# A conv/attention kernel: the first slab of each layer staged in two parts, other slabs' moves and the loads reordered

**Profile.** How to read it: one execution, slowest core, us unless ns; L and a number is a source line. 1 busy time by engine, 2 the same in 40 slices (tenths; PEclk the granted TensorE clock), 3 DMA queues, 4 the chain that set the end, 5 groups by cost and what they waited for, 6 DMA issues and landing times. The chain is left out here.

```text
span 463.5 us, 13999 instructions; the slowest of 8 cores (458.2 to 463.5 us)
## 1 busy us (share of the span) xinstructions
PE 377.9 (82%) x5074; PEld 335.1 (72%) x5074; DVE 296.8 (64%) x1317; ACT 194.0 (42%) x606; POOL 186.8 (40%) x392
## 2 busy tenths in 40 slices
PE   0359695668599999649879999759999996999996
PEld 0349595267488999339769999438889885889885
DVE  4737787543367766961456766966777764677774
ACT  1524346127265555435267555446315773111110
POOL 4122000004367757201145556515555543555773
PEclk9997888669979999759989999758999995999998
DMA  6497920032322200003323200000000000000011
GB/s 163 137 210 126 250 44 0 0 73 58 82 64 50 49 16 0 2 10 67 79 61 78 55 15 1 1 0 6 4 4 6 3 4 4 4 3 5 21 30 29
DMA packets 16469, 21.01 MB, mean 45 GB/s; under 512 B 9584, under 2 KB 10624, under 8 KB 16368
## 3 DMA queue, kind: packets, MB, share of 16 engines
q1 hardware_dynamic: 14560, 13.50, 13.0%
q0 software_dynamic: 1408, 5.83, 5.2%
q10 hardware_dynamic: 432, 0.78, 0.6%
HBM read 7.72 MB, written 0.79 MB: 18 GB/s over the span
## 5 line engine op out<-in xcount | busy, mean ns | idle before, releaser
L764 PE MATMUL bank<-fronts,w_part 112*128 112x32 bf16 x2298 | 112.1, 182 | 8.7 <-DVE fronts L1428 4.6
L544 POOL TENSOR_TENSOR below<-fronts 112x64 f32<-112x64 f32 x260 | 75.6, 291 | 77.2 <-DVE fronts L1409 56.7
L764 PEld LDWEIGHTS bank<-fronts,w_part 112*128 112x128 bf16 x2298 | 88.6, 98 | 24.3 <-issue 3.2
L678 PE MATMUL bank<-w_conv,taps 128*128 128x288 f32 x504 | 79.4, 304 | 8.6 <-ACT v_ring L939 8.4
L787 PE MATMUL bank<-fronts,w_part 112*128 112x64 bf16 (+1 forms) x1155 | 81.6, 199 | 0.0
L678 PEld LDWEIGHTS bank<-w_conv,taps 128*128 128x128 f32 x504 | 72.3, 193 | 10.2 <-ACT v_ring L939 9.0
L1409 DVE TENSOR_TENSOR fronts<-bank,below 112x32 f32<-112x32 f32 x514 | 73.4, 183 | 7.2 <-PE bank L764 3.3
L476 POOL TENSOR_TENSOR qk_lo<-qk_now,qk_hi 128x384 fp32r<-128x384 f32 x30 | 32.7, 1090 | 81.2 <-ACT v_ring L939 75.2
L787 PEld LDWEIGHTS bank<-fronts,w_part 112*128 112x128 bf16 x1155 | 53.8, 99 | 0.0
L804 PE MATMUL bank<-fronts,one_part 112*128 112x128 bf16 (+3 forms) x195 | 44.0, 233 | 0.8 <-ACTq L1029 0.5
L937 ACT CAST qk_hi<-bank 128x192 fp32r<-128x192 f32 x64 | 21.2, 331 | 47.8 <-PE bank L685 33.1
(11 more groups left out here) (184 smaller groups left out, 670.1 us busy)
## 6 DMA issues: line engine op xcount, KB each, us to landing
taps<-xm SPq DMA_DIRECT2D x21, 160.0 KB, 2.4
taps<-xh SPq DMA_DIRECT2D x35, 80.0 KB, 2.2
raw<-in_taps POOLq DMA_DIRECT2D x2, 720.0 KB, 8.4
raw<-in_raw_small POOLq DMA_DIRECT2D x2, 720.0 KB, 8.9
taps_c<-taps SPq DMA_DIRECT2D x34, 40.0 KB, 2.0
taps<-xm SPq DMA_DIRECT2D x21, 63.0 KB, 6.7
taps_c<-taps SPq DMA_DIRECT2D x34, 36.0 KB, 2.0
raw<-in_taps POOLq DMA_DIRECT2D x2, 576.0 KB, 8.2
```

The source lines that it names most:

```text
L544: pool.tensor_tensor(below[0:SPAN, s % BELOWS, at:, :], fronts[0:SPAN, s, at:2, 1:1 + U], upper(s, at, 2 - at)[:, :, 1:1 + U], ALU.subtrac ...
L678: pe.matmul(ps_qkv[b % 2][:, 0:3 * CQ], pass_pixels(p, o % SLOTS, b), w_conv[l][:, p, :], start=(p == 0), stop=False)
L764: mm = pe.matmul(out, w_part[part][0:SPAN, 3 * way + du, :], front[:, :, du:du + U], start=first and du == 0, stop=last and du == 2, skip_ ...
```

**Timings so far.**

| what | us |
|---|---|
| time, median of 3 runs | 463.9 (461.95 to 464.18) |
| the profiled execution's own time | 465.38 |
| its span, slowest core (core 4) | 463.5 |
| spans of the 8 cores | 458.2 to 463.5 |
| busy: TensorE, VectorE, ScalarE, GpSimd | 377.9, 296.8, 194.0, 186.8 |
| attention: last VectorE operation of the norm, then first conv matmul | starts at 16.70, starts at 20.16 |
| layer 1: TensorE idle before the first conv matmul | 4.17, until 97.72 |
| layer 1: VectorE's split of slab 0 (64x640), and its shifted copies (128x630) | 0.88, and 0.49 and 0.48 |
| layer 1: ScalarE's two copies of slab 0 after it (32x640) | 0.72 for the last |
| layer 2: TensorE busy in 220 to 228 us, and in 228 to 236 us | 5.74, and 4.79 |

**Computes.**

```python
def _gn(v, G=16, eps=1e-05):
    B_, C_, H_, W_ = v.shape
    g = v.reshape(B_, G, C_ // G, H_, W_)
    m = jnp.mean(g, axis=(2, 3, 4), keepdims=True)
    s = jnp.var(g, axis=(2, 3, 4), keepdims=True)
    return ((g - m) / jnp.sqrt(s + eps)).reshape(v.shape)
...
x = x + _L0_conv_ref(_gn(x), ...)   # 1x1 conv, 3x3 depthwise, channel attention, 1x1 conv
x = x + _L1_conv_ref(_gn(x), ...)   # 1x1 conv, 3x3 depthwise, 8x8 patch FFT product, layer norm, 1x1 conv
x = x + _L2_conv_ref(_gn(x), ...)   # the same with other weights
x = x + _L3_conv_ref(_gn(x), ...)   # four scans of a 5-tap conv: down, up, right, left
```

**Patch.** Slab 0 of a phase is staged in two parts, rows 0 to 5 and rows 6 to 9. VectorE instead of ScalarE normalises the first pair, ScalarE only rounds and copies; the first matmuls take two blocks of the first part, then two of the second. In the conv layers the second pair is normalised right after the first, slab 1's moves are issued by GpSimd's queue, SyncE issues the last four moves of a slab after waiting for its shifts but ahead of the next slab's, and VectorE stages slab 3 at the end of round 1 and not before the statistics of slab 0. GpSimd's loads of the layer weights wait for other counts of attention blocks. The diff, cut:

```diff
@@ -264,6 +266,8 @@
 
         def moves(phase, o):
 
+            if phase and o == 1:
+                return (0, 0)
             whole = (0, 0) if o == 0 else (2, 0) if phase == 0 else (3, 0)
             return (whole[0], 3 if phase == 0 else 6)
 
...
+
+        PARTS_OF_FIRST = [(0, 6), (6, STAGED)]
...
+        def move_centre(eng, phase, o):
+
+            k, e, h = o % SLOTS, (o // 2) % 2, HALF * (o % 2)
+            done = second_centre if phase and o == 1 else t_ready[k]
+            eng.dma_start(taps[0:HALF, k, 1].bitcast(F32), xm[h:h + HALF, e].bitcast(F32)).then_inc(done, 16)
+            eng.dma_start(taps[HALF:HALF + WHOLE, k, 1].bitcast(F32), xh[h:h + WHOLE, e].bitcast(F32)).then_inc(done, 16)
+            if phase:
+                eng.dma_start(taps[HALF + WHOLE:128, k, 1].bitcast(F32), xh[h:h + WHOLE, e].bitcast(F32)).then_inc(done, 16)
+
+        def move_rows(eng, phase, o, dx):
+
+            k, e, h = o % SLOTS, (o // 2) % 2, HALF * (o % 2)
+            done = second_rows if phase and o == 1 else c_ready[k]
+            src = xm[h + WHOLE:h + C, e] if o and dx == 1 else taps[WHOLE:C, k, dx]
+            for dy in range(2):
+                at = PART * (3 * dy + dx)
+                eng.dma_start(taps_c[at:at + PART, k, 0:STAGED - dy, :].bitcast(F32), src[:, dy:, :].bitcast(F32)).then_inc(done, 16)
+
         @block.sync
         def _(sp):
 
...
-                        sp.wait_ge(centre, phase + 1)
-                    if phase == 0:
+                            move_centre(sp, phase, o)
+                        else:
+                            sp.wait_ge(centre, 2)
+                        k, e, h = o % SLOTS, (o // 2) % 2, HALF * (o % 2)
                         src = xm[h + WHOLE:h + HALF, e] if o else taps[WHOLE:HALF, k, 1]
                         for dy in range(3):
                             sp.dma_start(taps[WHOLE * dy:WHOLE * (dy + 1), k, 2, 0:SLAB_ROWS, 0:W - 1].bitcast(F32), src[:, dy:dy + SLAB_ROWS, 1:W].bitcast(F32)).then_inc(c_ready[k], 16)
                     else:
-                        for dx in (1, 0, 2):
-                            if dx == 0:
-                                sp.wait_ge(staged, phase * SLABS + o + 1)
-                            src = xm[h + WHOLE:h + C, e] if o and dx == 1 else taps[WHOLE:C, k, dx]
-                            for dy in range(2):
-                                at = PART * (3 * dy + dx)
-                                sp.dma_start(taps_c[at:at + PART, k, 0:STAGED - dy, :].bitcast(F32), src[:, dy:, :].bitcast(F32)).then_inc(c_ready[k], 16)
+                        if o == 0:
+                            sp.wait_ge(centre, 2 * phase + 2)
+                            move_rows(sp, phase, 0, 1)
+                            sp.wait_ge(staged, phase * SLABS + 1)
+                            move_rows(sp, phase, 0, 0)
+                            move_rows(sp, phase, 0, 2)
+                        if o >= 2:
+                            if o > 2:
+                                sp.wait_ge(staged, phase * SLABS + o)
+                                move_rows(sp, phase, o - 1, 0)
+                                move_rows(sp, phase, o - 1, 2)
+                            sp.wait_ge(parts, phase * PAIRS + o // 2 + 1)
+                            if o >= SLOTS:
+                                sp.wait_ge(conv_done, BLOCKS * ((phase - 1) * SLABS + o - SLOTS + 1))
+                            move_centre(sp, phase, o)
+                            move_rows(sp, phase, o, 1)
+                        if o == SLABS - 1:
+                            sp.wait_ge(staged, phase * SLABS + o + 1)
+                            move_rows(sp, phase, o, 0)
+                            move_rows(sp, phase, o, 2)
 
 
...
@@ -435,20 +477,22 @@
                 pool.dma_start(*load).then_inc(raw_loaded[l], 16)
 
             pool.wait_ge(x_in[PAIRS - 1], 16)
+            raw_load(1, small_load(1))
             raw_load(1, taps_load(1, slice(0, SPLIT)))
+            pool.wait_ge(att_conv, 1)
             raw_load(1, taps_load(1, slice(SPLIT, TAPS)))
-            pool.wait_ge(c_ready[0], moved(0, 0)[1])
+            pool.wait_ge(att_conv, 3)
             for dst, src in ATT_LOADS:
                 pool.dma_start(dst, src).then_inc(att_loaded, 16)
-            raw_load(1, small_load(1))
             for n, (dst, src) in enumerate(LOADS):
                 if n < 3:
-                    pool.wait_ge(att_conv, (4, 7, 10)[n])
+                    pool.wait_ge(att_conv, (5, 8, 11)[n])
                 pool.dma_start(dst, src).then_inc(loaded, 16)
+            pool.wait_ge(att_conv, 13)
             raw_load(2, small_load(2))
-            pool.wait_ge(att_conv, 13)
+            pool.wait_ge(att_conv, 15)
             raw_load(2, taps_load(2, slice(0, SPLIT)))
-            pool.wait_ge(att_conv, 16)
+            pool.wait_ge(att_conv, 17)
             raw_load(2, taps_load(2, slice(SPLIT, TAPS)))
 
             def split_scan_weights(n):
...
@@ -515,14 +559,20 @@
             for t in (rows_in, cols_in):
                 pool.dma_start(t[C:HALF, :, :], d["ones_rows"]).then_inc(ones_in, 16)
             for l in range(2):
+                pool.wait_ge(parts, (l + 1) * PAIRS + 1)
+                move_centre(pool, l + 1, 1)
+                move_rows(pool, l + 1, 1, 1)
+                pool.wait_ge(staged, (l + 1) * SLABS + 2)
+                move_rows(pool, l + 1, 1, 0)
+                move_rows(pool, l + 1, 1, 2)
                 for o in range(SLABS + 1):
                     run(gain, l, o - 2)
                     run(low, l, o, 0)
                     if o < SLABS - 1:
                         run(low, l, o, 1)
-                    if l == 0 and o < SCAN_PIECES // 2:
-                        split_scan_weights(2 * o)
-                        split_scan_weights(2 * o + 1)
+                    if l == 0 and 0 < o <= SCAN_PIECES // 2:
+                        split_scan_weights(2 * o - 2)
+                        split_scan_weights(2 * o - 1)
                     if o == SLABS - 1:
                         gains_ahead(l)
                 gain(l, FIRST_HALF)
...
-                        pe.wait_ge(centre, 1)
-                        pe.wait_ge(centre_act, 2)
-                    elif passes[0] == 0:
-                        pe.wait_ge(staged, 1)
-                    else:
-                        pe.wait_ge(c_ready[0], moved(0, 0)[1])
-                    for k in range(BLOCKS):
-                        for p in passes:
-                            mm = pe.matmul(ps_att[k][:, 0:6 * C], att_pixels(p, 0, k), flat(w_att[:, p]), start=(p == 3), stop=(p == ATT_PASSES - 1))
-                        if passes[0] == 6:
-                            mm.then_inc(att_conv, 1)
+                for part in range(2):
+                    for passes in ((3, 4, 5), (0, 1, 2)):
+                        if passes[0] == 3:
+                            pe.wait_ge(centre, part + 1)
+                            pe.wait_ge(centre_act, part + 1)
+                        else:
+                            pe.wait_ge(staged if part else first_shifted, 1)
+                        for k in (2 * part, 2 * part + 1):
+                            for p in passes:
+                                pe.matmul(ps_att[k][:, 0:6 * C], att_pixels(p, 0, k), flat(w_att[:, p]), start=(p == 3), stop=False)
+                pe.wait_ge(c_ready[0], moved(0, 0)[1])
+                for k in range(BLOCKS):
+                    pe.matmul(ps_att[k][:, 0:6 * C], att_pixels(ATT_PASSES - 1, 0, k), flat(w_att[:, ATT_PASSES - 1]), start=False, stop=True).then_inc(att_conv, 1)
 
             pe.wait_ge(w_built[0], 1)
             pe.wait_ge(cleared, 1)
...
+            def first_copies(phase):
+
+                for part, (lo, hi) in enumerate(PARTS_OF_FIRST):
+                    act.wait_ge(first_normal, 2 * phase + part + 1)
+                    ins = act.copy(xh[:, 0, lo:hi], xn[:, 0, lo:hi]).then_inc(first_hi, 1)
+                    if phase == 0:
+                        wait(act, pool_cleared, 1 - part)
+                        act.copy(taps[HALF:HALF + WHOLE, 0, 1, lo:hi], xn[0:WHOLE, 0, lo:hi])
+                        ins = act.copy(taps[HALF + WHOLE:128, 0, 1, lo:hi, 0:W - 1], xn[0:WHOLE, 0, lo:hi, 1:W])
+                    else:
+                        for to in (HALF, HALF + WHOLE):
+                            ins = act.copy(taps[to:to + WHOLE, 0, 1, lo:hi], xn[0:WHOLE, 0, lo:hi])
+                    ins.then_inc(centre_act, 1)
+
             def normalise_x(phase, e):
                 k = e % 2
                 n = e + phase * PAIRS
...
@@ -964,8 +1019,8 @@
 
             for l in range(2):
                 norm(NORM1 + l)
-                act.wait_ge(gn_ready, NORM1 + l + 1)
-                normalise_x(l + 1, 0)
+                first_copies(l + 1)
+                normalise_x(l + 1, 1)
...
@@ -987,8 +1042,6 @@
                         save_xs(l, FIRST_HALF, 1)
                     if o != 1:
```

(98 more changed lines are left out.)

42 lines of the change are left out of this document (18 added, 24 removed).

**Predicted.** TensorE was taken to bound the kernel wherever fed, the change acting at the three openings and the stalls behind them. Sum: 4 + 2 x 5 = 14 us, from 463.9 to 450 us, with 442 to 460 holding 8 times in 10.

**Outcome.** The edit saved 2.5% of the run time.

The changed kernel takes 453.57 us (median of 4 runs, 452.73 to 454.46) against 464.04 us for the kernel before on the same chip (461.95 to 465.16). The medians lie 10.5 us apart. The ratio of the runs is 0.9754, with a 95% interval of 0.9723 to 0.9784, which by the same 464.04 us would be 11.4 us.

What follows compares the result with a forecast made beforehand.

Steps and rivals of the forecast that it cites:

- the attention's term: Attention opening: of 6.7 us lost to TensorE's stall and the low clock behind it, 4 us would be gained.
- the layers' term: Each conv layer: 1 + 0.5 + 3.5 = 5 us gained, part of the wait returning at a later slab's moves.
- The main cause, the queue of moves in the conv layers: Conv layers: TensorE's 5.15 us idle before 127.10 came from slab 3's late moves; removing it counted 3.5 us a layer.
- The order on VectorE: Conv layers: slab 3 staged behind slab 0's statistics, credited together with its earlier moves for the 3.5 us a layer.
- The first matmul 1 us sooner in each layer: Conv layer openings: the first matmul needs only six of ten rows, so comes about 1 us sooner.
- The wait for slab 1's last channels: Conv layers: slab 1's moves leave SyncE's queue, so the 1.17 us wait should shrink; 0.5 us a layer counted.
- The step on the loads: Attention opening: weight loads sharing the DMA engines are now spread, though nearly as many bytes start there; 4 of 6.7 us.
- The step on the split: Attention opening: split first slab starts TensorE half a microsecond sooner, slab 1 follows about 1 us later; net nothing.
- the stall's move: Attention: VectorE waited 6.54 us for slab 2's move, said issued at 29.40 and landed at 33.98; TensorE stood 4.22 us.
- The way to end slower: GpSimd's nine issues delay spectra 3 us in both layers, loads only move the attention's stall: 468 us; slower 0.04.

**Why the prediction was right and where it was not.**

The prediction said 450 us, in 442 to 460, from 4 us in the attention and 5 us in each conv layer. The kernel took 453.6. The direction and the place of the gain were right; the attention's term had the wrong sign, and the layers' term was too small. These two errors partly offset each other: with the layers as forecast and the attention as measured the time would have been about 458 us. "After the norm" below means counted from VectorE's last operation of a phase's group norm, the one that writes gshift.

**The main cause, the queue of moves in the conv layers: right, and larger than said.** Each layer became 6.6 us shorter (108.5 to 101.8 and 107.2 to 100.6 us, medians of 8 cores). In the kernel before, TensorE stood for 5.15 us in slab 2 of layer 1 because VectorE, working in order, waited for slab 3's moves ahead of the statistics of slab 0. That stall is gone. Slab 3's moves are issued 15.2 us after the norm instead of 22.9, since the nine moves of slab 1 no longer stand ahead of them in SyncE's queue: with slab 1's moves put back on SyncE, slab 3's went back to 22.5 us and the layers lost 2.4 and 0.9 us. The Trainium skill, in "DMA: Bandwidth & Descriptors", section "Issuing engines are not separate DMA queues", says that a second issuing engine only saves the time that the sequencer takes to issue, usually small beside the transfer. The trace agrees that time in the issuing queue was saved, but here the moves are small, nine issues take some 5.5 us, and waits stand between them in order, so the saving was not small.

**How large it was.** The prediction put 3.5 us a layer on the stall, since part of the wait would return at a later slab, and 1.5 us on what comes ahead of it. Comparing the same matmul in both kernels (medians of 8 cores), the changed one is 1.8 us ahead just before the stall in layer 1, 8.2 us just after it, and 6.5 us from the next slab's spectra on; in layer 2 it is 2.3, 6.9 and 6.3 us. So the end of the stall, with the slow clock that stood behind it in some cores, brought 6.4 and 4.6 us, and part did come back, as forecast: 1.7 and 0.6 us. It came back mostly as a wait for VectorE's product, 1.43 us in layer 1 and 0.96 in layer 2 in every core, and not for a slab's moves. Net the stall is worth 4.7 and 4.0 us where 3.5 were counted. One thing that was not counted is the clock: in core 4 the granted clock was 0.50 behind the stall of layer 1 (127 to 132 us), the lower of the two levels (1.2 GHz), and nine matmuls took 2.53 us; in the changed kernel it was 1.00 there, and the same nine took 1.47.

**The order on VectorE: a second remedy for the same stall, not needed beside the first.** The prediction credited both, the late staging of slab 3 and its earlier moves, without telling them apart. The kernel before with the late staging alone gained 2.0 and 3.8 us of the 6.6. The changed kernel with the old order lost nothing: its layers took 100.5 and 99.9 us, 1.4 and 0.7 less than with the new order, since slab 4's moves queue behind slab 3's staging.

**The first matmul 1 us sooner in each layer: right in kind, a little large.** It comes 2.6 us after the norm's last operation instead of 3.45, so 0.8 us sooner. With slab 0 staged whole again the layers took 0.5 and 0.8 us more.

**The wait for slab 1's last channels, counted at 0.5 us a layer: right in layer 1 only.** There the wait of 1.1 to 1.2 us that six of the eight cores had is gone. In layer 2 a wait of 1.2 to 1.3 us is there in every core of the changed kernel, where before one core alone had it (0.98 us).

**The attention's 4 us: wrong, it became 3.6 us longer.** Three parts of the change act there, and they were told apart at the time from the norm to slab 7's shift, and from there to the next norm (medians of 8 cores). The split first slab costs 3.4 us, the new order of the loads brings 2.0 us, and the later builds of the weights cost about 2 us; together 3.4 us, which is the measured 3.6 within the scatter.

The step on the loads was right in kind and too large: with slab 0 whole and the new loads, slab 2 was staged 11.6 us after the norm instead of 16.1 before, but more than half of that was lost again, first of all to a wait for slab 3's moves, and 2.0 us were left at slab 7.

The step on the split failed outright. The prediction saw that slab 1 would follow about 1 us later (its shift moved from 7.8 to 9.0 us after the norm) and called this "net nothing". But slab 2's moves follow slab 1's. With the new loads, this 1 us put them behind a load of 576 KB, ahead of which they stood with slab 0 whole, and they came to be used 17.2 us after the norm instead of 11.6. Staging slab 0 whole again brought the attention from 76.8 to 73.2 us. That order is not the whole of it: with the old loads slab 2's moves stood 0.5 us behind a load of 720 KB with slab 0 whole and with the split alike, and the split still brought slab 2 about 3 us later. Why it does so there is open. The Trainium skill says, in "DMA: Bandwidth & Descriptors", section "Queues, rings and completion order", that each DMA engine takes turns between its queues by packets. The trace does not contradict it, yet taking turns did not protect the small moves: issued 0.7 us behind the load they were used 7.8 us later in core 0, and issued 1.5 us ahead of it, 3.6 us later and without a wait.

The builds two blocks later are not in the prediction at all. They lengthen the attention's last slab from 11.1 to 12.9 us. Putting loads and builds back together left the attention at 76.9 us, since the 2 us that the builds gave back were lost with the loads. The builds are also why slab 0 whole, with slab 7 staged 2.0 us earlier than before (42.8 against 44.8 us after the norm), only comes out even at 73.2 us.

The prediction also read the stall's move wrongly. It took the row at 29.40 for slab 2's; that was slab 3's, and slab 2's were issued at 24.90 and 25.55, so that they took over 8 us to be used. Had this been seen, right behind a load of 720 KB issued at 24.41, the part that bulk loads play in it would have been in plain view. And it took the 6.7 us of stall and slow clock from core 4, where there was more to lose than in most cores: TensorE's longest idle stretch at this place was 4.22 us there and 3.0 us in the median core before, and 4.5 us in the median core of the changed kernel.

**The way to end slower** had two halves. GpSimd's nine issues holding up the low parts and the spectra did not happen: TensorE's first spectrum matmul of slab 0 comes 15.2 us after the norm in core 4, against 15.9 before. The loads only moving the attention's stall did happen in substance, as the stall stayed.

Left open: how the 6.6 us divide exactly, since the early moves and the late staging overlap, and no run has slab 1 on GpSimd's queue with the second pair normalised late; and the kernel with slab 0 split only in the conv layers and the builds left where they were, which was not run.

**What to carry to other kernels.**

When an engine that works in order waits for a transfer, look at when the transfer was issued and what stood ahead of it in the issuing queue: moving one slab's issues to another engine brought a slab two places behind it 7.7 us sooner. A micro-optimisation at one opening that delays the next small transfer by 1 us can put it behind a large load and cost several; check the order of issue of small moves against bulk loads, with the times of both rows side by side. When several parts of a change act in one stage, take the stage apart at a point between them: here three effects of +3.4, -2.0 and +2 us would otherwise look like one. And cut the trace at the same event in every core before trusting one: the slowest core can be an outlier in just the phase in question.

**What the runs showed that was not expected.**

- The attention before took 77.6 us in core 4, the slowest and so the profiled one, and 72.4 to 75.2 us in the other seven. Core 4 alone, read before and after (77.6 and 77.7), would say that the attention did not change; the medians say 3.6 us longer.
- Slab 2's moves, 160 and 80 KB in two issues, were used 3.6 us after their issue when they went 1.5 us ahead of a load of 576 KB, and 7.8 us after it when they went 0.7 us behind it.
- In core 0 of the changed kernel TensorE waited 4.64 us at 32.36 for slab 1's last move, and ran at a granted clock of 0.54 in the window 30 to 35 us. So the same load caught one slab's move in one core and the next slab's in another (the long stall of core 4 was for slab 2), at nearly the same cost.
